# First products of the setup: row 0 in three pieces over two queues, GpSimd adds the identity, W0 in long runs, seven products ahead

**Profile.** How to read it: one execution, slowest core, us unless ns; L and a number is a source line. 1 busy time by engine, 2 the same in 40 slices (tenths; PEclk the granted TensorE clock), 3 DMA queues, 4 the chain that set the end, 5 groups by cost and what they waited for, 6 DMA issues and landing times.

```text
span 719.9 us, 11308 instructions
## 1 busy us (share of the span) xinstructions
PE 709.4 (99%) x3688; PEld 618.3 (86%) x3688; DVE 380.8 (53%) x783; ACT 250.1 (35%) x363; POOL 0.8 (0%) x7
## 2 busy tenths in 40 slices
PE   5999999999999999999999999999999999999998
PEld 5999999888888888888888888888888888888887
DVE  6531225846555555555555656555555555655555
ACT  5321115614142323343333433242434242424234
POOL 0000000000000000000000000000000000000000
PEclk9999999999999999999999999999999999999999
DMA  9310146587787878686868787888877778888794
GB/s 327 107 60 29 59 147 205 194 275 264 249 278 241 287 226 295 224 302 220 297 222 296 236 282 249 265 264 256 253 265 261 261 255 275 255 266 257 231 338 187
DMA packets 96125, 170.21 MB, mean 236 GB/s; under 512 B 9714, under 2 KB 22258, under 8 KB 96114
## 3 DMA queue, kind: packets, MB, share of 16 engines
q1 hardware_dynamic: 96114, 170.08, 71.3%
HBM read 161.66 MB, written 8.39 MB: 236 GB/s over the span
## 4 chain that ended last, share of the span: by engine, by line
PE 96%; DVE 3%; DMA 1%; ACT 0%; issue 0%; SPq 0%; DVEq 0%
PE d_base L898 24%; PE c L863 22%; PE d_m L907 16%; PE r L789 7%; PE r L838 6%; PE c L789 5%; PE r L829 4%; PE c L879 3%; PE d_base L789 2%; PE r L892 2%; PE c L877 1%; DVE q_lo L500 1%; PE c L898 1%; DMA m_raw<-in_m2ext 1%; PE r L874 1%; PE r L907 1%
## 5 line engine op out<-in xcount | busy, mean ns | idle before, releaser
L423 ACT ACTIVATE sign<-mask_in 128x1024 fp32r<-128x1024 int32 x124 | 129.4, 1057 | 225.3 <-DMA mask_in<-in_mask 225.3
L898 PE MATMUL d_base<-q_hi,x3t 128*128 128x512 f32 (+1 forms) x496 | 195.7, 398 | 0.0
L863 PE MATMUL c<-pv_hi,yt 128*128 128x456 f32 (+1 forms) x512 | 182.3, 389 | 0.0
L907 PE MATMUL d_m<-sign,x3t 128*128 128x512 f32 x480 | 149.2, 392 | 0.0
L593 DVE TENSOR_SCALAR sign<-mask_in 128x1024 fp32r<-128x1024 int32 x124 | 84.2, 690 | 120.7 <-DMA mask_in<-in_mask 120.1
L863 PEld LDWEIGHTS c<-pv_hi,yt 128*128 128x128 f32 x512 | 96.2, 188 | 20.5
L898 PEld LDWEIGHTS d_base<-q_hi,x3t 128*128 128x128 f32 x496 | 92.7, 188 | 19.0 <-DVE out_sb L689 3.7
L907 PEld LDWEIGHTS d_m<-sign,x3t 128*128 128x128 f32 x480 | 90.1, 188 | 20.2
L863 PE MATMUL c<-pv_lo,yt 128*128 128x512 f32 (+1 forms) x256 | 97.6, 381 | 0.0
L898 PE MATMUL d_base<-q_lo,x3t 128*128 128x512 f32 (+1 forms) x248 | 96.4, 389 | 0.0
L689 DVE SCALAR_TENSOR_TENSOR out_sb<-d_m,coeff_sb,out_sb 64x512 f32<-64x512 f32 x120 | 90.0, 750 | 5.3
(11 more groups left out here) (124 smaller groups left out, 742.3 us busy)
## 6 DMA issues: line engine op xcount, KB each, us to landing
mask_in<-in_mask SPq DMA_DIRECT2D x248, 512.0 KB, 5.5
x_in<-in_x SPq DMA_DIRECT2D x16, 512.0 KB, 5.5
out_x<-out_sb SPq DMA_DIRECT2D x30, 256.0 KB, 5.4
m_raw<-in_m2ext SPq DMA_DIRECT2D x8, 580.0 KB, 8.4
q_raw<-in_w3t SPq DMA_DIRECT2D x8, 512.0 KB, 5.7
last_mask<-in_mask SPq DMA_DIRECT2D x8, 512.0 KB, 8.4
a_raw<-in_labelers SPq DMA_DIRECT2D x30, 128.0 KB, 2.1
m_raw<-in_w SPq DMA_DIRECT2D x7, 512.0 KB, 3.5
```

The lines of the kernel that those rows point to most:

```text
L423: nc.scalar.activation(sign[:, s % RING, :, :], mask_in[:, s % RING, :, :], ACT.Copy, scale=2.0, bias=-1.0).then_inc(sign_odd, 1)
L863: ins = mm(c_ps[h][:, 0:n_cols], yt[:, k, a, :], b[:, k, cols], start=(k == 0 and n == 0), stop=False)
L898: ins = mm(ps, x3t[:, k, a:a + 2, :].rearrange("p b n -> p (b n)"), b[:, k, cols], start=(k == 0 and n == 0), stop=(k == KT - 1 and n == 2))
L907: ins = mm(ps[:, :], x3t[:, k, 2 * b:2 * b + 2, :].rearrange("p l n -> p (l n)"), signs[:, b, :], start=(k == 0), stop=(k == KT - 1))
```

**Old kernel.**

| | before |
|---|---|
| device time, median of 3 (lowest, highest) | 722.27 us (722.19, 722.51) |
| profiled execution: its time, its span | 721.71 us, 719.9 us |
| TensorE matmul busy | 709.4 us (99%), 3688 matmuls |
| VectorE, ScalarE, GpSimd busy | 380.8, 250.1, 0.8 us |
| chain that ended last | TensorE 96%, VectorE 3%, DMA 1% |
| HBM read, written | 161.66 MB, 8.39 MB |
| granted TensorE clock, mean | 1.0 |

**Task.**

```python
x = x + x @ W0.T + 0.5 * (x @ loraA[picks]) @ loraB.T            # per sequence one of 5 loraA
x = x + einsum('bct,bcd->bdt', x, W1[cond])                        # mixes the 64 tokens, one of 16 matrices
logits = x @ Wr.T + 5 * onehot(lang)                               # 8 experts, top 2, softmax gates
x = x + x @ W2.T + 2 * einsum(x @ A[e], gates, B)                  # low-rank experts
x = x + x @ W3.T + b + coeff * (x @ (2 * mask - 1))                # mask: 1024 x 1024 int32 per sequence
```

**Modification.**

- W0 is laid out on the host so that each partition's part of a block is one run of 4 KB (before: eight runs of 512 B).
- Row 0 of m2 comes in three pieces, one for each column cut: pieces 0 and 1 are issued by ScalarE's queue, piece 2 by SyncE's. ScalarE and VectorE split it piece by piece, and TensorE waits piece by piece.
- The first two tiles of block 1 are loaded early too, as those of block 0 were, and the rest of both blocks later.
- In this first phase GpSimd adds the identity instead of VectorE.
- Block 1 takes its steps 0, 1, 2 and 3 after steps 0, 1, 2 and 4 of block 0 (before: after steps 1, 3, 5 and 7).
- TensorE makes seven 128 x 128 products of the identity into a bank that is later overwritten, as soon as the identity exists.

```diff
-        w0_v = w0.rearrange("(k p) (i c) -> i p k c", p=P, c=P)
+        w0_v = w0.rearrange("i p (k c) -> i p k c", c=P)
...
-            sp.dma_start(m0_raw[0][:, 0:FIRST, :], w0_v[0][:, 0:FIRST]).then_inc(first_in, 16)
-            for k in range(KT):
+            sp.dma_start(m0_raw[0][:, 0:FIRST, :], w0_v[0][:, 0:FIRST]).then_inc(first_in[0], 16)
+            sp.dma_start(m2_raw[:, 0, cuts[2]:], m2_v[0][:, cuts[2]:]).then_inc(piece_in[2], 16)
+            sp.dma_start(m0_raw[1][:, 0:FIRST, :], w0_v[1][:, 0:FIRST]).then_inc(first_in[1], 16)
+            for k in range(1, KT):
                 sp.dma_start(m2_raw[:, k, :], m2_v[k]).then_inc(m2_in[k], 16)
-                if k == 0:
-                    sp.dma_start(m0_raw[0][:, FIRST:, :], w0_v[0][:, FIRST:]).then_inc(m0_in[0], 16)
-                elif k == 1:
-                    sp.dma_start(m0_raw[1][:, :, :], w0_v[1]).then_inc(m0_in[1], 16)
+                if k <= 2:
+                    sp.dma_start(m0_raw[k - 1][:, FIRST:, :], w0_v[k - 1][:, FIRST:]).then_inc(m0_in[k - 1], 16)
...
+            pool.wait_ge(ident_ok, 2)
+
+            def pool_diag(tile):
+                return nc.gpsimd.tensor_tensor(tile, tile, ident[:, :], ALU.add)
+
+            pool.wait_ge(first_in[0], 16)
+            pool_diag(m0_raw[0][:, 0, :]).then_inc(first_diag, 1)
+            pool.wait_ge(piece_in[0], 16)
+            pool_diag(m2_raw[:, 0, 0:P]).then_inc(m2_diag, 1)
+            pool.wait_ge(first_in[1], 16)
+            pool_diag(m0_raw[1][:, 1, :]).then_inc(first_diag, 1)
+            for k in range(1, KT):
+                pool.wait_ge(m2_in[k], 16)
+                pool_diag(m2_raw[:, k, P * k:P * k + P]).then_inc(m2_diag, 1)
...
-            act.wait_ge(first_diag, 1)
-            hi(m0_hi[0][:, 0:FIRST, :], m0_raw[0][:, 0:FIRST, :]).then_inc(first_hi_ok, 1)
-            for k in range(KT):
+            for c in range(2):
+                act.dma_start(m2_raw[:, 0, cuts[c]:cuts[c + 1]], m2_v[0][:, cuts[c]:cuts[c + 1]])\
+                    .then_inc(piece_in[c], 16)
+
+            def first_hi(i):
+                act.wait_ge(first_diag, i + 1)
+                hi(m0_hi[i][:, 0:FIRST, :], m0_raw[i][:, 0:FIRST, :]).then_inc(first_hi_ok, 1)
+
+            first_hi(0)
+            for c in range(3):
+                cols = slice(cuts[c], cuts[c + 1])
+                if c == 0:
+                    act.wait_ge(m2_diag, 1)
+                else:
+                    act.wait_ge(piece_in[c], 16)
+                hi(m2_hi[:, 0, cols], m2_raw[:, 0, cols]).then_inc(piece_hi_ok, 1)
+            first_hi(1)
+            for k in range(1, KT):
                 act.wait_ge(m2_diag, k + 1)
                 hi(m2_hi[:, k, :], m2_raw[:, k, :]).then_inc(m2_hi_ok, 1)
-                if k == 0:
-                    act.wait_ge(m0_in[0], 16)
-                    hi(m0_hi[0][:, FIRST:, :], m0_raw[0][:, FIRST:, :]).then_inc(m0_hi_ok, 1)
-                elif k == 1:
-                    act.wait_ge(m0_diag, 1)
-                    hi(m0_hi[1][:, :, :], m0_raw[1][:, :, :]).then_inc(m0_hi_ok, 1)
+                if k <= 2:
+                    act.wait_ge(m0_in[k - 1], 16)
+                    hi(m0_hi[k - 1][:, FIRST:, :], m0_raw[k - 1][:, FIRST:, :]).then_inc(m0_hi_ok, 1)
...
-            def m2_diagonal(k):
-                dve.wait_ge(m2_in[k], 16)
-                add_diag(m2_raw[:, k, P * k:P * k + P]).then_inc(m2_diag, 1)
-
-            dve.wait_ge(first_in, 16)
-            add_diag(m0_raw[0][:, 0, :]).then_inc(first_diag, 1)
-            dve.wait_ge(first_hi_ok, 1)
-            lo(m0_lo[0][:, 0:FIRST, :], m0_raw[0][:, 0:FIRST, :], m0_hi[0][:, 0:FIRST, :]).then_inc(first_lo_ok, 1)
-            m2_diagonal(0)
-            for k in range(KT):
-                if 2 <= k < KT - 1:
-                    m2_diagonal(k + 1)
-                dve.wait_ge(m2_hi_ok, k + 1)
+            def first_lower(i):
+                dve.wait_ge(first_hi_ok, i + 1)
+                lo(m0_lo[i][:, 0:FIRST, :], m0_raw[i][:, 0:FIRST, :], m0_hi[i][:, 0:FIRST, :]).then_inc(first_lo_ok, 1)
+
+            first_lower(0)
+            for c in range(3):
+                cols = slice(cuts[c], cuts[c + 1])
+                dve.wait_ge(piece_hi_ok, c + 1)
+                lo(m2_lo[:, 0, cols], m2_raw[:, 0, cols], m2_hi[:, 0, cols]).then_inc(piece_lo_ok, 1)
+            first_lower(1)
+            for k in range(1, KT):
+                dve.wait_ge(m2_hi_ok, k)
                 lo(m2_lo[:, k, :], m2_raw[:, k, :], m2_hi[:, k, :]).then_inc(m2_lo_ok, 1)
-                if k < 2:
-                    m2_diagonal(k + 1)
-                if k == 0:
-                    m0_lower(0, slice(FIRST, KT))
-                    dve.wait_ge(m0_in[1], 16)
-                    add_diag(m0_raw[1][:, 1, :]).then_inc(m0_diag, 1)
-                elif k == 1:
-                    m0_lower(1)
+                if k <= 2:
+                    m0_lower(k - 1, slice(FIRST, KT))
...
-                    first = j == 0 and k < FIRST
+                    first = k < FIRST
                     if arriving and n == 0:
                         pe.wait_ge(first_hi_ok if first else m0_hi_ok, j + 1)
-                        pe.wait_ge(m2_hi_ok, k + 1)
+                        if k > 0:
+                            pe.wait_ge(m2_hi_ok, k)
                     elif arriving and n == 1:
                         pe.wait_ge(first_lo_ok if first else m0_lo_ok, j + 1)
-                    elif arriving:
-                        pe.wait_ge(m2_lo_ok, k + 1)
+                    elif arriving and k > 0:
+                        pe.wait_ge(m2_lo_ok, k)
                     for c in range(3):
                         w = cuts[c + 1] - cuts[c]
+                        if arriving and k == 0 and n != 1:
+                            pe.wait_ge(piece_hi_ok if n == 0 else piece_lo_ok, c + 1)
                         ins = mm(set_ps[j][c][:, 0:w], a[:, k, :], b[:, k, cuts[c]:cuts[c + 1]],
                                  start=(k == 0 and n == 0), stop=(k == KT - 1 and n == 2))
                 if k == KT - 1:
                     ins.then_inc(m0_used, 1)
 
 
+            pe.wait_ge(ident_ok, 2)
+            for n in range(WARM):
+                mm(r2[:, 0:P], ident[:, :], ident[:, :], start=True, stop=True)
             ahead = iter(range(KT))
             for k in range(KT):
                 setup_step(0, k, True)
-                if k % 2 == 1:
+                if k in (0, 1, 2, 4):
                     setup_step(1, next(ahead), True)
...
-        "w0": arr("L0_cond_W"),
+        "w0": arr("L0_cond_W").reshape(8, 128, 8, 128).transpose(2, 1, 0, 3).reshape(8, 128, 1024),
```

More of the change, by code:

```diff
@@ L61, in layers_kernel @@
     FIRST = 2
+    WARM = 7
     LANG_BIAS = 5.0
@@ L175, in layers_kernel @@
         m0_in = [sem("m0_in0"), sem("m0_in1")]
-        first_in, first_diag, first_hi_ok, first_lo_ok = (sem(n) for n in ("first_in", "first_diag", "first_hi_ok",
-                                                                           "first_lo_ok"))
+        piece_in = [sem(f"piece_in{c}") for c in range(3)]
+        piece_hi_ok, piece_lo_ok = sem("piece_hi_ok"), sem("piece_lo_ok")
+        first_in = [sem("first_in0"), sem("first_in1")]
+        first_diag, first_hi_ok, first_lo_ok = sem("first_diag"), sem("first_hi_ok"), sem("first_lo_ok")
         m0_diag, m0_hi_ok, m0_lo_ok, m0_used = sem("m0_diag"), sem("m0_hi_ok"), sem("m0_lo_ok"), sem("m0_used")
@@ L402, in _ @@
                     p_hi(2 * i2 + j, j)
-                    act.wait_ge(m0_diag, 2 * i2 + j + 2)
+                    act.wait_ge(m0_diag, 2 * i2 + j + 1)
                     hi(m0_hi[j][:, :, :], m0_raw[j][:, :, :]).then_inc(m0_hi_ok, 1)
```

**Effect.** The edit hardly moved the run time (-0.32%).

The changed kernel takes 719.86 us (median of 8 runs, 718.94 to 720.60) against 722.24 us (8 runs, 721.67 to 722.51): the ratio is 0.9968, 95% interval 0.9959 to 0.9977, 2.4 us saved. The profiled execution took 719.44 us, its span is 717.6 us (before 721.71 and 719.9 us).

The account below looks back on a forecast made before the run. TensorE was taken as busy almost without a break from 7.30 us, so its start, first speed and late operands count. Start 2.1 us plus clock 1.6 us, less 0.6 us for later waits, gave 3.1 us: 719.1 us, between 718.2 and 720.6.

Parts of the forecast that it names:

- The start, 2.1 us earlier: Setup's first product: starts near 5.2 us instead of 7.30, needing only row 0's first third and the first W0 tile.
- Adding the clock to the start: First real products: about eleven save 0.15 us each at full speed, 1.6 us on top of the earlier start.
- 0.6 us off for later waits: Behind the first product: row 1's wait loses 0.8 us in place of 0.7 us of old waits; 0.5 us more deducted.
- The full clock: Seven identity products keep TensorE busy from about 1.5 us, so the clock is up when or soon after real work comes.
- Row 1 ready at 9.2 us: Second factor's row 1: lands near 7.6 us, then addition and 1.17 us rounding; TensorE waits from near 8.4 us.
- the way to no gain that the prediction named: Start: ScalarE's table load, shared bandwidth, row 0 ready only at 7 us, clock falls, row 1 late: 722.5 us.
- The deduction of 0.5 us: First two blocks: 0.5 us off for lower parts and the next W0 block, with four steps to hide behind, not five.

**Why the prediction was right, and where its sum was off.**

**The forecast**: faster, by 3.1 us to 719.1 us. Measured: 719.86 us, 2.4 us faster, within the range. Direction and place were right.

**The main cause.** The gain is work that needs only row 0 of the second factor, done before row 1 is there, and a row 1 that is ready a little sooner. TensorE catches up with row 1 in both kernels, and what is left of the first two blocks then nearly sets the end of the setup. Row 1's lower part came at 11.76 us with 129 products left before the change, and at 10.91 us with 120 left after it. The 0.85 us and nine products of 0.178 us (1.6 us) make 2.45 us; block 2 began 2.54 us earlier in the profiled executions, and the median fell by 2.4 us. With block 1's steps put back in their old order alone, the kernel took 721.39 us, 1.5 us of the 2.4 us gone: TensorE ran out of work again and waited for row 3.

**The start, 2.1 us earlier.** This is the term of the sum that was too big, by 0.7 us. The prediction let the first W0 tile land near 3.1 us and the first product start at 5.2 us. The tile landed at 4.22 us, and the first product started at 5.93 us, 1.37 us earlier than before. The tile shares the transfers with the pieces: with the pieces issued behind it on one queue its addition began at 3.34 us and not at 4.37 us. But that kernel was slower, 720.71 us, since row 1 came 1.87 us later. Where the first products run at full speed, an earlier start alone would have bought little: TensorE reached row 1 just when its high part was ready, and waited for its lower part.

**Adding the clock to the start.** The prediction added 1.6 us for full speed to the start and took 0.6 us off for later waits, 1.0 us in all behind the first product. In the profiled execution at full speed this came out: from the first product to block 2 it was 27.76 us before and 26.59 us after, 1.17 us less, and with the 1.37 us of the start that makes the 2.54 us. But the speed alone was worth less than 1.6 us. The same changed kernel with its first products at half speed began block 2 only 0.91 us later, because TensorE then had no wait for row 1: it ended step 0 of both blocks at 11.05 us, when row 1's lower part was ready. At full speed it ended them at 9.6 us, with row 1's high part ready at 9.5 us and its lower part at 10.9 us. Start and speed serve one goal, to have both step 0s done when row 1's operands are there; beyond that, speed fills a wait.

**The full clock.** It was forecast for the first real products in general, and it came only in some executions. In one of the changed kernel (719.44 us) they took 0.18 us, in another (720.03 us) 0.32 us, and block 2 began at 32.52 and 33.43 us. The seven identity products end near 4.8 us. In the kernel with ten of them the speed had risen by about 4.9 us, while they still ran, and five runs lay between 718.75 and 719.71 us; the changed kernel beside it took 718.77 to 720.73 us, with the same median. Without any, the kernel took 720.97 us. So the identity products shorten the time; that ten of them give full speed each time is likely from the times, and not shown. The Trainium skill (TensorE: Matmul & The Clock Gate, What's actually happening) says that the array has two clocks, 1.2 and 2.4 GHz, and that activity releases the higher one; the trace agrees with 0.32 and 0.18 us for the same product. The granted clock of the profile's windows reads 1.00 from 7.3 to 10 us in both executions, so only the durations show it.

**Row 1 ready at 9.2 us.** Measured 9.46 us; its landing, forecast near 7.6 us, was right (GpSimd began its addition at 7.58 us). It depends on parts that the prediction did not price: with W0 in 512 B runs row 1 was rounded at 10.70 us and the kernel took 720.74 us. Where row 0 comes whole from one queue, row 1 is in time, but nothing of the gain was left (722.36 us): TensorE waited 2.79 us ahead of its first product and then worked at half speed until 13.6 us. This is near the way to no gain that the prediction named, a row 0 that is late and a clock that falls in the wait; whether the clock had risen before the wait, no trace shows.

**The deduction of 0.5 us** for lower parts and the next W0 block cannot be told from the rest: the weight loads waited 0.33 us for row 1's lower part and 0.36 us ahead of block 2, where the kernel before had waits of 0.20 and 0.33 us. Behind block 2, 0.1 us of the gain was lost (2.54 us at its start, 2.43 us behind the setup).

**What stays open.** Why row 1 came 1.87 us later with the three pieces on one queue: 0.95 us is its later issue, the other 0.9 us was not isolated. The one queue alone does not do it, since with row 0 whole on the same queue row 1 came at 7.58 us. Without identity products too, the times scatter by 1.4 us (719.98 to 721.34 us), so the moment at which the speed doubles may vary by itself.

**What to carry to other kernels.**

While operands arrive, find the ones that the bottleneck engine catches up with, and count the work left when the last of them comes; only an earlier arrival of that operand or more work that doesn't need it moves the end. Gains in start time and in clock ahead of that point do not add up in full. The runs suggest that products that are there to raise the clock should run until the first real product: with seven, which ended 1.1 us ahead of it, some executions got the clock and some did not.

**What the runs showed of the hardware.**

- GpSimd's addition of 128x128 fp32 took 0.45 to 0.47 us beside an idle VectorE and up to 1.58 us beside VectorE's subtractions (10 took 10.7 us); VectorE's own took 0.29 us. The Trainium skill (GPSIMD Engine Reference, Specifications) says that the two share their SBUF interfaces and contend when VectorE reads two inputs there; the trace agrees. It cost little here, since row 1's addition took 0.67 us and the later rows had time.
- With row 0 in three pieces, row 1 came 1.87 us sooner when two of them were issued by a second queue (7.58 against 9.45 us); 0.95 us of this is the earlier issue. The Trainium skill (DMA: Bandwidth & Descriptors, Issuing engines are not separate DMA queues) says that issuing from several engines saves only the time of issuing; here the whole differed by twice that. But a second queue is not needed for it: with row 0 in one transfer on a single queue row 1 also came at 7.58 us.
- 512 B runs in a small part of a queue's traffic delayed the row behind them by 1.45 us, though the first tile in such runs landed no later.
